# Gated delta attention in chunks: half of the head pairs crossed between partition halves, old-state products late in the step, keys scaled by ScalarE

**Profile.** The page is one execution under the profiler, slowest core; times in us unless marked ns, Lnnn a source line. Parts: engine busy times, 40 slices in busy tenths (PEclk is TensorE's granted clock), DMA queues, the critical chain, the costliest instruction groups (busy, mean ns, idle before and its releaser), DMA issues.

```text
span 1492.6 us, 58127 instructions
## 1 busy us (share of the span) xinstructions
PE 1227.9 (82%) x25554; PEld 1030.9 (69%) x25618; DVE 1189.4 (80%) x1829; ACT 866.4 (58%) x1751; POOL 630.3 (42%) x632
## 2 busy tenths in 40 slices
PE   5775999898855467999899999899899899898781
PEld 3332566565523457889889889889889889888771
DVE  5898989888999389778778778778778778778715
ACT  3465767686755445565565665665665665664430
POOL 3475000000375444545545545555455455554320
PEclk9698999999996678999999999999999999999985
DMA  9353333442568523223233233233233233231100
GB/s 296 72 199 127 144 130 138 148 152 108 186 164 156 123 61 64 64 58 72 56 66 73 51 71 72 50 72 73 49 72 70 53 63 66 64 63 40 29 8 4
DMA packets 250785, 135.39 MB, mean 91 GB/s; under 512 B 213875, under 2 KB 231546, under 8 KB 250496
## 3 DMA queue, kind: packets, MB, share of 16 engines
q1 hardware_dynamic: 244576, 119.65, 30.1%
q0 software_dynamic: 5952, 11.97, 4.3%
HBM read 68.78 MB, written 64.49 MB: 89 GB/s over the span
## 4 chain that ended last, share of the span: by engine, by line
PE 48%; ACT 9%; DVE 5%; issue 4%; another core or an unknown queue 0%; DMA 0%; POOL 0%; POOLq 0%; SPq 0%; ACTq 0%; DVEq 0%
PE PS L861 7%; PE PS L947 5%; PE PS L985 4%; PE PS L961 4%; PE PS L958 4%; PE PS L924 4%; PE PS L846 4%; PE PS L873 4%; ACT gam L1051 3%; PE PS L900 3%; PE PS L908 3%; PE PS L934 2%; PE PS L887 2%; PE PS L974 2%; ACT gate L1117 2%
## 5 line engine op out<-in xcount | busy, mean ns | idle before, releaser
L624 DVE SCALAR_TENSOR_TENSOR conv<-PS,taps,conv 128x1023 f32<-128x1023 f32 (+2 forms) x288 | 363.3, 1280 | 38.6 <-ACT conv L428 31.6
L377 PE MATMUL PS<-xT,w_qkv 128*128 128x512 f32 x384 | 207.2, 668 | 63.4 <-DVE conv L624 50.7
L377 PEld LDWEIGHTS PS<-xT,w_qkv 128*128 128x128 f32 x384 | 74.5, 210 | 151.9 <-DVE conv L624 75.6
L1176 POOL TENSOR_TENSOR nv<-nv,k_norm 128x512 f32<-128x512 f32 x64 | 66.8, 1044 | 231.8 <-ACT nv L1058 231.8
L428 ACT ACTIVATE conv<-PS,taps 128x1024 f32<-128x1024 f32 x96 | 106.5, 1109 | 76.4 <-PE PS L377 75.2
L1225 DVE TENSOR_REDUCE rows_x<-prod 128x2 f32<-128x2 f32 (+18 forms) x304 | 130.9, 430 | 10.4
L1165 POOL TENSOR_TENSOR kg<-kq,gb 128x512 f32<-128x512 f32 x64 | 83.0, 1296 | 131.1 <-PE PS L961 125.0
L1107 ACT ACTIVATE yc<-PS 128x512 f32<-128x512 f32 x64 | 38.2, 597 | 164.1 <-PE PS L961 164.1
L861 PE MATMUL PS<-kq 64*64 64x128 f32 x2048 | 130.8, 279 | 2.0 <-DVE pT L1283 1.9
L438 ACT ACTIVATE act_out<-conv,conv_bias 128x1024 f32<-128x1024 f32 x96 | 110.1, 1146 | 33.8 <-DVE conv L624 30.2
L958 PE MATMUL PS<-qg,st 64*64 64x64 f32 x2048 | 124.6, 220 | 0.0
(11 more groups left out here) (219 smaller groups left out, 3003.1 us busy)
## 6 DMA issues: line engine op xcount, KB each, us to landing
qkv_scratch<-act_out SPq DMA_DIRECT2D x96, 512.0 KB, 2.7
kq<-qkv_scratch SPq DMA_DIRECT2D x128, 256.0 KB, 4.0
v_in<-qkv_scratch SPq DMA_DIRECT2D x64, 256.0 KB, 5.3
moe_in<-zero SPq DMA_DIRECT2D x8, 320.0 KB, 6.3
rows_in<-moe_in POOLq DMA_DIRECT2D x8, 320.0 KB, 4.3
moe_out<-rows_out POOLq DMA_DIRECT2D x8, 320.0 KB, 3.1
res<-in_x SPq DMA_DIRECT2D x8, 256.0 KB, 5.8
w<-in_w SPq DMA_DIRECT2D x1, 2048.0 KB, 11.7
```

Source lines behind the costliest of these rows:

```text
L377: last = mm(ps[2 * (u % 3) + half][:], w[:, a, hp * P:(hp + 1) * P], xT[:, b * T + half * 512:b * T + (half + 1) * 512], start=True, stop= ...
L624: d.scalar_tensor_tensor(out=out, in0=pair_of(u)[:, 0:T - s], scalar=taps[:, hp, a, TAPS - 1 - s:TAPS - s], in1=out, op0=ALU.mult, op1=ALU ...
```

**Timings so far.**

| what | value |
|---|---|
| time, median of 3 runs (lowest, highest) | 1501.8 us (1500.62, 1502.36) |
| the profiled execution, its span | 1494.27 us, 1492.6 us |
| TensorE matmul busy, weight loads busy | 1227.9 us (82%), 1030.9 us (69%) |
| VectorE, ScalarE, GpSimd busy | 1189.4 us (80%), 866.4 us (58%), 630.3 us (42%) |
| chain that ended last, by engine | PE 48%, ACT 9%, DVE 5%, issue 4% |
| a step with an output product: L924 of one step to L924 of the next | 1025.01 to 1038.33 us |
| a step with gates: L947 of the step before to its own L947 | 1034.55 to 1052.27 us |
| output product L985, one step | 1.97 us |

**Task.**

```python
q, k, v = [silu(causal_conv(einsum('btd,cd->bct', xn, W), w, b)) for W, w, b in ...]
k = k / maximum(norm(k, axis=-1, keepdims=True), 1e-12)
alpha, beta = sigmoid(xn @ Wa.T + ba), sigmoid(xn @ Wb.T + bb)

def step(S, xs):
    kt, vt, qt, at, bt = xs
    v_old = einsum('bhij,bhj->bhi', S, kt)
    upd = vt - at[..., None] * v_old
    S = clip(at[..., None, None] * S + bt[..., None, None] * upd[..., :, None] * kt[..., None, :], -5.0, 5.0)
    return S, einsum('bhij,bhj->bhi', S, qt)

y = scan(step, 0, over the tokens) * silu(xn @ Wg.T + bg)
out = x + y @ Wo.T + moe(xn)
```

**Patch.** In four of the eight head pairs the tiles with channels on the partitions (queries, keys, values, the state and the decays beside them) hold their two heads in swapped halves, from the loads of weights and taps on; tiles with tokens on the partitions and the outputs do not, so that the products between the two kinds go from one half of the input partitions to the other half of the output's. The products are issued in the order 0, 4, 1, 5, ..., with the uncrossed pairs in one PSUM bank and the crossed pairs in the next; turned keys and values, outputs, residual and state update have half of two banks each in place of a bank. In TensorE's order `chain_z0` moves from the head of the step to behind the gates and the outputs, `chain_y` is split into an old-state part ahead of it and a new part behind it, `chain_s` comes last, and the keys are turned one step later, after `cum`. ScalarE copies the turned keys with the decay at the chunk's end as scale, one instruction per pair, ahead of `halves1`; GpSimd's multiplication `end_keys` is dropped. The gates use banks 6 and 7. VectorE's `residual` moves behind `update_peaks`. The fallback's loads are changed to suit, and the norms' columns too.

```diff
+        C_AT, Y_AT, Z_AT, S_AT = (1, 0), (1, 256), (3, 0), (3, 256)
+        region = lambda at: PS[:, at[0]:at[0] + 2, at[1]:at[1] + 256]
+        flat2 = lambda ap: ap.rearrange("p (a h) t -> p a (h t)", a=2)
+        cell = lambda at, half, hp: ps[at[0] + hp // 4][head[half], at[1] + hp % 4 * CK:at[1] + hp % 4 * CK + CK]
+        crossed = lambda hp, h: 1 - h if hp >= HP // 2 else h
+        FOURS = [hp for m in range(HP // 2) for hp in (m, m + HP // 2)]
...
                     for h in range(2):
-                        last = mm(ps[6 + hp // 4][head[h], hp % 4 * P:(hp % 4 + 1) * P], kq[head[h], f % 2, hp, 0, :],
+                        last = mm(ps[6 + hp // 4][head[crossed(hp, h)], hp % 4 * P:(hp % 4 + 1) * P], kq[head[h], f % 2, hp, 0, :],
                                   kq[head[h], f % 2, hp, :, :].rearrange("p i t -> p (i t)"), start=True, stop=True)
                 last.then_inc(kq_ps, 1)
 
-            def turn_keys(f, z):
-                if ok(z + 1):
-                    pe.wait_ge(nvc_ready, z + 2)
+            def turn_keys(f, c):
+                if ok(c):
+                    pe.wait_ge(yc_ready, c + 1)
+                if f - LAG + 1 >= 0:
+                    pe.wait_ge(nvc_ready, f - LAG + 2)
                 elif f >= 1:
-                    pe.wait_ge(kt_copied, f)
+                    pe.wait_ge(kd_ready, f)
                     pe.wait_ge(km_ready, f)
-                for hp in range(HP):
+                for hp in FOURS:
                     for h in range(2):
-                        last = mm(ps[C_BANK][head[h], hp * CK:(hp + 1) * CK], kq[head[h], f % 2, hp, 0, :], ident[head[h], head[h]],
-                                  start=True, stop=True)
+                        last = mm(cell(C_AT, crossed(hp, h), hp), kq[head[h], f % 2, hp, 0, :], ident[head[h], head[h]], start=True, stop=True)
                 last.then_inc(kt_ps, 1)
...
                 if c >= B:
                     pe.wait_ge(s_ready, c - B + 1)
                 pe.wait_ge(kgqg_ready, c + 1)
-                if c == 1:
-                    pe.wait_ge(r_ready, 1)
+                if c >= 1:
+                    pe.wait_ge(w_ready, c)
                 if c >= 2:
-                    pe.wait_ge(w_ready, c - 1)
+                    pe.wait_ge(s_ready, c - 1)
+                for hp in FOURS:
+                    for h in range(2):
+                        last = mm(cell(Z_AT, crossed(hp, h), hp), kg[head[h], c % RING_KG, hp, :], st[head[h], bat(c), hp, :], start=True, stop=True)
+                last.then_inc(z0_ps, 1)
+
+            def chain_w(c):
+                pe.wait_ge(r_ready, c + 1)
+                pe.wait_ge(x12_ready, c + 1)
+                pe.wait_ge(x11_ready, tau(c) + 1)
+                if c >= 1:
+                    pe.wait_ge(s_ready, c)
                 for hp in range(HP):
                     for h in range(2):
-                        last = mm(ps[Z_BANK][head[h], hp * CK:(hp + 1) * CK], kg[head[h], c % RING_KG, hp, :], st[head[h], bat(c), hp, :],
-                                  start=True, stop=True)
-                last.then_inc(z0_ps, 1)
-
-            def chain_w(c):
-                pe.wait_ge(r_ready, min(c + 2, NCH))
-                pe.wait_ge(x12_ready, c + 1)
-                pe.wait_ge(x11_ready, tau(c) + 1)
-                for hp in range(HP):
+                        last = mm(cell(Z_AT, h, hp), xt[head[h], bat(c), hp, :], r[head[h], c % 2, hp, :], start=True, stop=True)
+                last.then_inc(w_ps, 1)
+
+            def chain_y_state(c):
+                pe.wait_ge(kgqg_ready, c + 1)
+                if c >= 1:
+                    pe.wait_ge(yc_ready, c)
+                pe.wait_ge(nvc_ready, min(c + 3, NCH))
+                for hp in FOURS:
                     for h in range(2):
-                        last = mm(ps[Z_BANK][head[h], hp * CK:(hp + 1) * CK], xt[head[h], bat(c), hp, :], r[head[h], c % 2, hp, :],
-                                  start=True, stop=True)
-                last.then_inc(w_ps, 1)
+                        last = mm(cell(Y_AT, crossed(hp, h), hp), st[head[h], bat(c), hp, :], qg[head[h], c % RING, hp, :],
+                                  start=(hp % 4 == 0), stop=False, skip_group_check=True)
+                last.then_inc(ys_ps, 1)
 
             def chain_s(c):
                 pe.wait_ge(w_ready, c + 1)
                 pe.wait_ge(kd_ready, c + 1)
-                if c >= 1:
-                    pe.wait_ge(s_ready, c)
-                if bat(c) == 1:
-                    pe.wait_ge(gate_ready, 4 * (tau(c) + 1))
+                pe.wait_ge(r_ready, min(c + 2, NCH))
+                for hp in FOURS:
+                    for h in range(2):
+                        last = mm(cell(S_AT, crossed(hp, h), hp), kd[head[h], c % RING_KD, hp, :], w[head[h], hp, :], start=True, stop=True)
+                last.then_inc(s_ps, 1)
+
+            def chain_y_new(c):
+                pe.wait_ge(p_ready, c + 1)
+                pe.wait_ge(w_ready, c + 1)
+                pe.wait_ge(ys_ps, c + 1)
                 for hp in range(HP):
                     for h in range(2):
-                        last = mm(ps[S_BANK][head[h], hp * CK:(hp + 1) * CK], kd[head[h], c % RING_KD, hp, :], w[head[h], hp, :],
-                                  start=True, stop=True)
-                last.then_inc(s_ps, 1)
-
-            def chain_y(c):
-                pe.wait_ge(p_ready, c + 1)
-                if c >= 1:
-                    pe.wait_ge(yc_ready, c)
-                for hp in range(HP):
-                    for h in range(2):
-                        o = ps[Y_BANK][head[h], hp * CK:(hp + 1) * CK]
-                        mm(o, st[head[h], bat(c), hp, :], qg[head[h], c % RING, hp, :], start=True, stop=False, skip_group_check=True)
-                    for h in range(2):
-                        o = ps[Y_BANK][head[h], hp * CK:(hp + 1) * CK]
-                        last = mm(o, w[head[h], hp, :], pT[head[h], c % RING, hp, :], start=False, stop=True, skip_group_check=True)
+                        last = mm(cell(Y_AT, h, hp), w[head[h], hp, :], pT[head[h], c % RING, hp, :],
+                                  start=False, stop=(hp % 4 == 3), skip_group_check=True)
                 last.then_inc(y_ps, 1)
 
-            def gates(c):
+            def gates(c, f):
                 t = tau(c)
-                if c >= 1:
-                    pe.wait_ge(yc_ready, c)
-                    pe.wait_ge(s_ready, c)
+                pe.wait_ge(p_ready, min(f + 1, NCH))
+                pe.wait_ge(m_ready, min(f + 1, NCH))
                 for j in range(4):
...
             for i in range(-1, SLOTS):
                 f, z, c = i, i - LAG, i - LATE
-                if ok(z):
-                    chain_z0(z)
                 if ok(f + 1):
                     cum(f + 1)
+                if ok(f - 1):
+                    turn_keys(f - 1, c - 1)
                 if ok(c):
                     double1(c)
...
                 if ok(c):
                     chain_w(c)
                 if ok(c) and bat(c) == 1:
-                    gates(c)
+                    gates(c, f)
                 if c % 2 == 0 and ok(c - 2):
                     outputs((c - 2) // 2)
                 if ok(c):
+                    chain_y_state(c)
+                if ok(z):
+                    chain_z0(z)
+                if ok(c):
+                    chain_y_new(c)
                     chain_s(c)
-                    chain_y(c)
-                if ok(f):
-                    turn_keys(f, z)
...
+                fn(gb[:, f % 2, 0:HP // 2, :], by_hp(E_BANK)[:, 0:HP // 2, :], ACT.Exp)
+                for h in range(2):
+                    last = fn(gb[head[h], f % 2, HP // 2:HP, :], by_hp(E_BANK)[head[1 - h], HP // 2:HP, :], ACT.Exp)
+                last.then_inc(gb_ready, 1)
 
...
             def copy_keys(f):
                 act.wait_ge(kt_ps, f + 1)
                 if f >= RING_KD:
                     act.wait_ge(s_ps, f - RING_KD + 1)
-                fn(kd[:, f % RING_KD, :, :], by_hp(C_BANK), ACT.Copy).then_inc(kt_copied, 1)
+                act.wait_ge(gam_ready, f + 1)
+                for hp in range(HP):
+                    last = fn(kd[:, f % RING_KD, hp, :], ps[C_AT[0] + hp // 4][:, hp % 4 * CK:(hp % 4 + 1) * CK], ACT.Copy,
+                              scale=gam[:, f % 2, hp, CK - 1:CK])
+                last.then_inc(kd_ready, 1)
...
                 f, z, c = i, i - LAG, i - LATE
                 if ok(f + 1):
                     decays(f + 1)
+                if ok(f - 1):
+                    copy_keys(f - 1)
...
-                if ok(f):
-                    copy_keys(f)
...
-            def end_keys(f):
-                pool.wait_ge(kt_copied, f + 1)
-                pool.wait_ge(gam_ready, f + 1)
-                g.tensor_tensor(kd[:, f % RING_KD, :, :], kd[:, f % RING_KD, :, :], vec(gam[:, f % 2, :, CK - 1]), ALU.mult).then_inc(kd_ready, 1)
-
...
-                if ok(f - 1):
```

(65 more changed lines are left out.)

35 lines of the change are left out of this document (17 added, 18 removed).

**Forecast.** It took a chunk loop through ScalarE's queue, 12.4 us per step, as the bound: four steps fall from about 56.3 to 55.3 us, sixteen times 1.0 is 16 us, giving 1485 us, range 1430 to 1530 us.

**After the run.** New time over old: 1.0319, so slower.

The change made the kernel slower: 1549.45 us (1542.34 to 1556.38, 4 runs) for 1501.45 us, a ratio of 1.0319 with a 95% interval of 1.0254 to 1.0385. The profiled execution has a span of 1554.5 us for 1492.6 us.

A forecast was written before the change was run, and what follows sets the result against it.

The forecast's parts named there:

- the loop's sum: Chunk loop closing every step through ScalarE and TensorE: pieces summed to 12.4 us; four steps from about 56.3 to 55.3 us.
- the output projection would be hidden behind ScalarE: Chunk loop, steps with an output product: its 1.9 us would be hidden in the new loop.
- The quarters do overlap: TensorE's chunk loop: if quarters overlap fully, crossed groups fall from 0.93 to about 0.6 us, keys-by-queries 1.9 to about 1.0.
- ScalarE's terms: ScalarE's queue in the chunk loop: decays 1.1 us, keys 1.75, halves 0.76 twice, pair decays 1.75, among others.
- Most of TensorE's saving is given back to ScalarE's queue: Chunk loop: of TensorE's some 2.7 us per step, four steps together would keep 1.0 us.
- a term of the loop: Old-state y, counted at 0.6 us in the chunk loop's 12.4 us per step.
- the 2.7 us of TensorE time: TensorE in the chunk loop: some 2.7 us saved per step if heads using all four array quarters overlap fully.
- The rival that was named: Chunk loop: quarters do not overlap, three crossed groups stay at 0.93 us, step 13.4 us, near 1535 us; no separate chance.
- The best case: Chunk loop: VectorE's 11.4 us per step the only limit, near 1400 us; held less likely, no number given.

**Why the prediction was wrong.**

It forecast 1485 us, faster, and the kernel took 1549.45 us, slower by 3.2%. A step of the chunk loop, one chunk of 64 tokens, took 15.17 us for 14.07 in the profiled executions.

**The main cause: TensorE's clock, which makes about half of the loss.** The change shortened TensorE's groups of products and at the same time lengthened ScalarE's queue ahead of the inverse's halves, so that TensorE waited 1.4 us in every step at a place where it had waited 0.6 us in 600 us of the loop; the faster groups also stopped inside themselves, for 0.5 us per step. With these gaps the granted clock fell from 2.4 to 1.2 GHz, for 28% of the loop; the kernel before holds 2.4 GHz there. Uncrossed work ran at half speed in the loop itself: the solve took 1.98 us for 1.10, the output projection 2.99 us for 1.97. The proof is a kernel that only adds work of no use, 1.0 us of wide products per step in TensorE's waits: the clock rose to 0.99 of full speed, and the time fell from 1.0319 to 1.0160 of the kernel before, so that half of the loss was gone. The step of the profiled execution fell from 15.17 to 14.37 us, 0.80 of the 1.10 us lost; of the four executions of each kernel these were one of the two longest and the shortest, so that half is the safer figure. The Trainium skill says in "TensorE: Matmul & The Clock Gate", section "What's actually happening", that the clock follows how busy the array has been of late; the trace agrees, with 0.50 in the slices from 1008 to 1014 us behind the gaps and 1.00 again behind a stretch without any; gaps of like size in the step after that were followed by no fall.

**The step that failed** is the loop's sum, which added TensorE's and ScalarE's pieces to "12.4 us" per step and came to 55.3 us for four. It took every TensorE term at full clock, though it made TensorE wait for ScalarE in the same loop. Four steps took 60.7 us (4 times 15.17). Its pieces, added again, give 12.47 us. With the clock held by the filling four steps took 57.5 us (4 times 14.37), the filling's own work among them. That the output projection would be hidden behind ScalarE failed with it: at half clock, solve and projection last 4.9 us from 1010.21 to 1015.1 us, while ScalarE had its copies ready at 1013.3 us, so that TensorE was the later one.

**What was right.** The quarters do overlap: crossed groups start 0.47 to 0.52 us apart, keys-by-queries takes 1.0 to 1.1 us for 1.9. ScalarE's terms hold: decays 1.15 us, keys 1.75, halves 0.76, pair decays 1.76, and the chain that ended last goes through them in the order that was named. "Most of TensorE's saving is given back to ScalarE's queue" was the right direction; its size stays open. With the keys' scaling given back to GpSimd, 1.15 us per step leave the queue. The step fell by 0.54 us, and the time from 1.0319 to 1.0254, which the intervals do not tell apart. With the waits filled and the clock mostly held in both kernels the time fell from 1.0160 to 0.9924, some 0.55 us per step (0.28 in the profiled executions, 14.37 to 14.09), but one product of the filling, about 0.4 us per step, left with it.

**What else was missing from the sum: the order.** With crossing and scaling both undone the kernel still took 1.0147 times as long as before, 14.52 us a step at full clock. That is about what the changed kernel lost with its clock held (1.0160), so that the new order, with the new places in PSUM and the decays in pieces, can make the other half of the loss; that the parts add up in this way is argued. The old-state products, put behind the solve, wait for the copy of the values (13.6 us in 600), and the turned values have a wait in front (13.1 us). The forecast counted the first as a term of the loop and not as a loss against before, and the second not at all.

**The crossing alone.** Given the new order and the old scaling, adding the crossing took the step from 14.52 to 14.63 us and the time from 1.0147 to 1.0254: a loss, from a TensorE that was busy 472.84 instead of 554.81 of 600 us, with the clock down to 0.93. With the waits filled as well the step was 14.09 us and the time 0.9924, so the crossing's gain is 0.43 us where the clock is held (0.97; 2.2% of the time, some 0.5 us), of the 2.7 us of TensorE time that it was to save.

**The rival that was named**, quarters that do not overlap, with 1535 us, did not come about; its side and nearly its time came from something else. The best case, VectorE as the only limit near 1400 us, was not reached by any kernel.

What the runs leave open is how the rest divides that stays with the clock held, 1.6% of the time (0.30 us per step in the profiled executions): the waits of the new order are in it, the filling's own work, and the stalls and stretched VectorE products below, but these were not separated.

**What to carry to other kernels.**

Before a speed-up of TensorE's groups is counted, ask who it will wait for then, and what its clock does in those waits: a saving that turns into gaps on TensorE can take back more than it gave, because the work that was not sped up then runs at half clock. A few products of no use in the gaps are a cheap test of how much of a loss, at the least, is the clock. And put an engine's new work behind, not ahead of, the instruction that the next engine waits for in the step; that follows from the 1.4 us that TensorE waited for the halves behind the key copies, but no run moved the copies behind the halves.

**What the runs showed of the hardware.**

**Stalls inside groups.** The faster TensorE stops in the middle of a group, with no semaphore to wait for. Timeline of TensorE, kernel after:

```profile
1036.37 0.45 PE L881 MATMUL PS<-kq 64*64 64x128 f32 x8
1037.67 0.89 PE L881 MATMUL PS<-kq 64*64 64x128 f32 x24 [0.85 <-issue]
```

Counted in the trace from 600 to 1400 us (starts of two successive weight loads of one line over 350 ns apart, gates and filling left out): 5 stalls and 3.0 us before, 36 and 27.9 us after, none with the crossing undone, 53 and 44.9 us with only the scaling undone. They come 130 or 131 records of the weight loads' queue apart, or three or six times as many (391, 783). With the products counted too, all 35 distances in the kernel after are multiples of 256 records, to within one. The instruction queue moves 205 packets of 16 KB, about three in a step. That the fetch of instructions does not keep up is argued from this spacing; it was not tested by itself. The Trainium skill gives 16 KB, 256 instructions, as a line of the instruction cache in "Advanced Engine Details and Errata", section "ISA Cache"; the packets' size and the spacing here agree.

**VectorE and GpSimd hold each other up.** Moved in time, the same VectorE product over 1024 elements per partition took 2.18 us for 1.23, and GpSimd's copy of 8 elements beside it 1.19 us for 0.19. The one that comes second waits. In 13 of the 16 such products of the kernel after, GpSimd's product `kg` had begun 0.27 to 0.29 us earlier, and VectorE's took 2.18 to 2.19 us; the copy, begun in the middle of it, ended 0.05 us behind it. With the crossing undone VectorE's product began 0.14 us ahead of `kg` and took 1.22 us, and `kg` took 2.21 us for 1.27. Timeline of both, kernel after:

```profile
1033.71 2.18 DVE L1249 TENSOR_TENSOR prod<-rows_m,rows_x 128x1024 f32<-128x1024 f32 x1
1034.75 1.19 POOL L1199 COPY g_end<-gb 128x8 f32<-128x8 f32 x1
```

Kernel before, where this product meets nothing on GpSimd:

```profile
1048.60 1.23 DVE L1223 TENSOR_TENSOR prod<-rows_m,rows_x 128x1024 f32<-128x1024 f32 x1
1056.76 0.19 POOL L1166 COPY g_end<-gb 128x8 f32<-128x8 f32 x1
```
